# Prologue of an eight-core transformer layer: first normalization through a ScalarE root, first context splits on VectorE, loads and first projections reordered

### Which function is being tuned?

```python
def _layernorm(x, axis=-1, eps=1e-05):
    m = jnp.mean(x, axis=axis, keepdims=True)
    v = jnp.var(x, axis=axis, keepdims=True)
    return (x - m) / jnp.sqrt(v + eps)

# x: (64, 32, 256)   ctx_1024: (64, 257, 256)   16 heads of 16
q = _proj_heads(query, Wq, bq) * (1.0 / math.sqrt(D))     # query = _layernorm(x)
k = _proj_heads(key, Wk, bk)                              # key = value = ctx_1024
v = _proj_heads(value, Wv, bv)
scores = jnp.einsum('bhqd,bhkd->bhqk', q, k)
attn = jax.nn.softmax(scores, axis=-1)
out = jnp.einsum('bhqk,bhkd->bhqd', attn, v)
...
x = x + _L0_xattn_ref(_layernorm(x), ctx_1024, ctx_1024, ...)
x = x + _L0_attn_ref(_layernorm(x), ...)
x = x + _L0_ffn_ref(_layernorm(x), ...)
```

### Which lines change?

The variance of the first two tiles gets its `+ eps` on VectorE, its square root on ScalarE (`Sqrt`), and one correction step with two reciprocals on VectorE, in place of the fifteen small steps on GpSimd. ScalarE runs a `Sqrt` on a constant ahead of it and an `Exp` on a constant behind it. VectorE makes `ctx_lo` of batches 0 and 1 (a new function, `split_first_ctx`), GpSimd from batch 2 on. The identity is loaded third and the context of batch 1 sixth; the three small loads move from SyncE to ScalarE. TensorE starts with eight transposes of the identity (`keep_warm`) and projects the queries ahead of the keys of batches 0 and 1; rounding and splitting of queries and keys move ahead of those of the value weights on ScalarE and VectorE.

```diff
--- before.py
+++ after.py
@@ -86,6 +86,7 @@
 VALUE_COLS = HEAD_DIM + 1
 SUM_SLOTS = 3
 GATHER_LEAD = BPT + 2
+WARM_TURNS_FIRST = 8
 
 
 def x_slot(t):
@@ -222,6 +223,10 @@
         lk_projected, lk_rounded, lk_split, dots_ready, dots_reduced = (
             sem("xa_" + n) for n in ("lk_projected", "lk_rounded", "lk_split", "dots_ready", "dots_reduced"))
 
+        small_loaded, first_ctx_split, first_var_ready, first_root_ready, first_step = (
+            sem("xa_" + n) for n in ("small_loaded", "first_ctx_split", "first_var_ready", "first_root_ready", "first_step"))
+        FIRST_CTX = 2
+        first_root, first_quotient, first_warm = (sb("xa_first_" + n, [P, EARLY]) for n in ("root", "quotient", "warm"))
         o_selected, oT_last_copied, last_stats, last_step = (sem("xa_" + n) for n in ("o_selected", "oT_last_copied", "last_stats", "last_step"))
         last_lk_rounded, last_lk_split = sem("xa_last_lk_rounded"), sem("xa_last_lk_split")
         own_bias_scaled, v_ones_set = sem("la_own_bias_scaled"), sem("la_v_ones_set")
@@ -286,6 +291,13 @@
 
         block = ctx.enter_context(nc.Block())
 
+        def wait_ctx_split(engine, n):
+
+            if n < FIRST_CTX:
+                engine.wait_ge(first_ctx_split, n + 1)
+            else:
+                engine.wait_ge(ctx_split, n - FIRST_CTX + 1)
+
         @block.sync
         def _(sp):
             tiles = io["x"].rearrange("(t p) d -> p t d", p=P)
@@ -295,7 +307,7 @@
             def load_batch(n):
                 b = n % BPT
                 if n >= BPT:
-                    sp.wait_ge(ctx_split, n - BPT + 1)
+                    wait_ctx_split(sp, n - BPT)
                 sp.dma_start(ctx_ring[:, b], io["ctxT"][n]).then_inc(ctx_loaded[b], 16)
 
             def load_row(n):
@@ -319,14 +331,13 @@
                     sp.wait_ge(yn_ready, t - (X_SLOTS - OWN) + 1)
                 sp.dma_start(g.x[:, x_slot(t)], tiles[:, t]).then_inc(rest_loaded[t % 2], 16)
 
+            sp.dma_start(g.ident[:, :], io["ident"]).then_inc(wk_loaded, 16)
             load_batch(0)
-            sp.dma_start(g.ident[:, :], io["ident"]).then_inc(q_loaded, 16)
             sp.dma_start(wq[:, :, :], io["xa_wq"]).then_inc(q_loaded, 16)
-            for dst, src in ((bk[:, :], "xa_bk"), (bq[:, :], "xa_bq"), (head_mask[:, :], "head_mask")):
-                sp.dma_start(dst, io[src]).then_inc(q_loaded, 16)
+            load_batch(1)
             sp.dma_start(wv[:, :, :], io["xa_wv"]).then_inc(wv_loaded, 16)
             sp.dma_start(ctx_last[:, :, :], io["ctx_last"]).then_inc(wv_loaded, 16)
-            for n in range(1, BPT):
+            for n in range(2, BPT):
                 load_batch(n)
             load_x(EARLY)
             sp.dma_start(wo[:, :, :], io["xa_wo"]).then_inc(late_loaded, 16)
@@ -376,14 +387,14 @@
                 var = g.norm_moments[:, slots, kinds, 1]
                 nc.gpsimd.tensor_scalar(half_var[:, slots, kinds], var, LN_EPS, -0.5, ALU.add, ALU.mult)
                 nc.gpsimd.tensor_scalar(var_eps[:, slots, kinds], var, LN_EPS, None, ALU.add).then_inc(guess_ready, 1)
-                pool.wait_ge(guess_ready, 2 * call + 1)
+                pool.wait_ge(guess_ready, 2 * call - 1)
                 nc.gpsimd.tensor_scalar(guess[:, slots, kinds].bitcast(I32), var_eps[:, slots, kinds].bitcast(I32), -0.5, float(RSQRT_BITS), ALU.mult, ALU.add).then_inc(guess_ready, 1)
 
             def refine_rstd(call, slots, kinds):
 
                 guess_rstd(call, slots, kinds)
-                pool.wait_ge(guess_ready, 2 * call + 2)
-                count, first = 4 * NEWTON_STEPS * call, guess[:, slots, kinds]
+                pool.wait_ge(guess_ready, 2 * call)
+                count, first = 4 * NEWTON_STEPS * (call - 1), guess[:, slots, kinds]
                 v, p, r = (z[:, slots, kinds] for z in (half_var, product, g.norm_rstd))
                 for k in range(NEWTON_STEPS):
                     old = first if k == 0 else r
@@ -449,10 +460,7 @@
                 ins = nc.gpsimd.memset(v[:, n], 1.0)
             ins.then_inc(values_set, 1)
             nc.gpsimd.memset(v_last[:, :, :, :], 1.0).then_inc(values_set, 1)
-            refine_rstd(0, slice(0, EARLY), slice(0, 1))
-            split_ctx(0)
-            split_ctx(1)
-            pool.wait_ge(q_loaded, 16 * 5)
+            pool.wait_ge(small_loaded, 16 * 3)
             for c in range(CH):
                 spread_q(0, c)
                 spread_q_lo(0, c)
@@ -608,20 +616,27 @@
                 act.wait_ge(own_o_turned, o + 1)
                 nc.scalar.activation(own_oT[o][:, :, :], own_turn[o], ACT.Copy).then_inc(own_oT_copied, 1)
 
-            act.wait_ge(wk_loaded, 16)
+            for dst, src in ((bk[:, :], "xa_bk"), (bq[:, :], "xa_bq"), (head_mask[:, :], "head_mask")):
+                nc.scalar.dma_start(dst, io[src]).then_inc(small_loaded, 16)
+            nc.scalar.activation(first_warm[:, 0:1], g.ones[:, 0:1], ACT.Sqrt)
+            act.wait_ge(wk_loaded, 32)
             nc.scalar.activation(wk_hi[:, :, :], wk[:, :, :], ACT.Copy).then_inc(w_rounded, 1)
+            act.wait_ge(first_var_ready, 1)
+            nc.scalar.activation(first_root[:, :], var_eps[:, 0:EARLY, 0], ACT.Sqrt).then_inc(first_root_ready, 1)
+            nc.scalar.activation(first_warm[:, 1:2], g.ones[:, 0:1], ACT.Exp)
             round_ctx(0)
+            copy_turned(tile_area[1], xn_turned, 1, xnT, xnT_copied)
             round_ctx(1)
-            copy_turned(tile_area[1], xn_turned, 1, xnT, xnT_copied)
+            act.wait_ge(bq_ready, 1)
+            copy_q(0, first_q_area)
+            round_q(0)
+            for c in range(CH):
+                round_k(0, c)
             act.wait_ge(wv_loaded, 32)
             nc.scalar.activation(wv_hi[:, :, :], wv[:, :, :], ACT.Copy).then_inc(w_rounded, 1)
             round_ctx(2)
-            act.wait_ge(bq_ready, 1)
-            copy_q(0, first_q_area)
-            round_q(0)
-            for n in range(2):
-                for c in range(CH):
-                    round_k(n, c)
+            for c in range(CH):
+                round_k(1, c)
             for n, t, b in tile_steps():
                 copy_v(n)
                 if n + 3 < BATCHES:
@@ -699,7 +714,8 @@
                 nc.vector.tensor_scalar(to[:, :], g.x[:, x_slot(t)], g.norm_moments[:, slot, kind, 0:1], g.norm_rstd[:, slot, kind:kind + 1], ALU.subtract, ALU.mult).then_inc(done, 1)
 
             def normalize_x(t):
-                dve.wait_ge(newton_step, 4 * NEWTON_STEPS * max(1, t))
+                if t > 1:
+                    dve.wait_ge(newton_step, 4 * NEWTON_STEPS * (t - 1))
                 if t > 0:
                     dve.wait_ge(xn_turned, t)
                 normalize(t, t, 0, xn, xn_ready)
@@ -720,6 +736,24 @@
 
                 return 1 + min(t + 1, TILES - EARLY) + min(t, TILES)
 
+            def invert_first_root():
+                var, rstd = var_eps[:, 0:EARLY, 0], g.norm_rstd[:, 0:EARLY, 0]
+                dve.wait_ge(first_root_ready, 1)
+                nc.vector.reciprocal(rstd, first_root[:, :]).then_inc(first_step, 1)
+                dve.wait_ge(first_step, 1)
+                nc.vector.tensor_tensor(first_quotient[:, :], var, rstd, ALU.mult).then_inc(first_step, 1)
+                dve.wait_ge(first_step, 2)
+                nc.vector.tensor_tensor(first_quotient[:, :], first_quotient[:, :], first_root[:, :], ALU.add).then_inc(first_step, 1)
+                dve.wait_ge(first_step, 3)
+                nc.vector.tensor_scalar(first_quotient[:, :], first_quotient[:, :], 0.5, None, ALU.mult).then_inc(first_step, 1)
+                dve.wait_ge(first_step, 4)
+                nc.vector.reciprocal(rstd, first_quotient[:, :]).then_inc(first_step, 1)
+                dve.wait_ge(first_step, 5)
+
+            def split_first_ctx(n):
+                dve.wait_ge(ctx_rounded, n + 1)
+                nc.vector.tensor_tensor(ctx_lo[:, n], ctx_ring[:, n], ctx_hi[:, n].bitcast(F32), ALU.subtract).then_inc(first_ctx_split, 1)
+
             def split_q(t):
                 dve.wait_ge(q_rounded, t + 1)
                 if t > 0:
@@ -782,7 +816,7 @@
                 ins.then_inc(own_bias_scaled, 1)
 
             def normalize_y(t):
-                dve.wait_ge(newton_step, 4 * NEWTON_STEPS * (3 + t))
+                dve.wait_ge(newton_step, 4 * NEWTON_STEPS * (2 + t))
                 if t > 0:
                     dve.wait_ge(yn_turned, t)
                 normalize(t, t + Y_SLOT, 1, yn, yn_ready)
@@ -893,17 +927,23 @@
             dve.wait_ge(x_loaded, 16)
             find_stats(range(EARLY), 0, 0)
             find_moments(range(EARLY), slice(0, 1), 1)
+            dve.wait_ge(moments_done, 1)
+            nc.vector.tensor_scalar(var_eps[:, 0:EARLY, 0], g.norm_moments[:, 0:EARLY, 0, 1], LN_EPS, None, ALU.add).then_inc(first_var_ready, 1)
             dve.wait_ge(w_rounded, 1)
```

(26 more changed lines are left out.)

### What does the profiler show before the change?

The page is one execution under the profiler, slowest core; times in us unless marked ns, Lnnn a source line. Parts: engine busy times, 40 slices in busy tenths (PEclk is TensorE's granted clock), DMA queues, the critical chain, the costliest instruction groups (busy, mean ns, idle before and its releaser), DMA issues. The chain is left out here.

```text
span 686.0 us, 23741 instructions; the slowest of 8 cores (679.6 to 686.0 us)
## 1 busy us (share of the span) xinstructions
PE 629.5 (92%) x9718; PEld 563.4 (82%) x9718; DVE 465.7 (68%) x1013; ACT 402.9 (59%) x901; POOL 360.4 (53%) x564
## 2 busy tenths in 40 slices
PE   3989999999999999999999999997678899999886
PEld 3879899898988998989989988886566788888676
DVE  2555675665675756666667665569549998888766
ACT  2657767767667676677776766644431353535341
POOL 5564564564573644645646655144027568786340
PEclk9999999999999999999999999999769999999999
DMA  7352222322223222222221211000184134331000
GB/s 177 68 105 67 66 74 69 97 75 66 75 51 96 76 64 51 58 52 59 50 68 43 59 43 43 13 7 1 31 303 132 62 105 173 118 130 63 1 1 16
DMA packets 42539, 49.85 MB, mean 73 GB/s; under 512 B 24184, under 2 KB 27964, under 8 KB 42432
## 3 DMA queue, kind: packets, MB, share of 16 engines
q1 hardware_dynamic: 42432, 48.33, 25.4%
HBM read 45.94 MB, written 0.33 MB: 67 GB/s over the span
## 5 line engine op out<-in xcount | busy, mean ns | idle before, releaser
L402 POOL TENSOR_TENSOR xa_ctx_lo<-xa_ctx_ring,xa_ctx_hi 128x516 fp32r<-128x516 f32 x64 | 82.4, 1288 | 97.7 <-ACT xa_ctx_hi L539 97.7
L565 ACT ACTIVATE xa_probs<-xa_score,xa_neg_max 128x257 f32<-128x257 f32 x256 | 102.7, 483 | 31.8 <-DVE xa_neg_max L736 31.8
L731 DVE SCALAR_TENSOR_TENSOR xa_kT_lo<-xa_kbank,xa_bk,xa_kT_hi 128x258 fp32r<-128x258 f32 x128 | 61.7, 483 | 51.5 <-ACT xa_kT_hi L552 47.8
L740 DVE COPY xa_probsT<-xa_ptrans 128x512 f32<-128x512 f32 x63 | 43.5, 691 | 72.3 <-PE xa_ptrans L1080 71.9
L552 ACT ACTIVATE xa_kT_hi<-xa_kbank,xa_bk 128x258 fp32r<-128x258 f32 x128 | 61.3, 482 | 42.3 <-PE xa_kbank L1046 41.5
L1046 PE MATMUL xa_kbank<-xa_ctx_hi,xa_wk_hi 128*128 128x258 f32 x256 | 79.7, 311 | 6.7 <-issue 3.4
L736 DVE TENSOR_REDUCE xa_neg_max<-xa_score 128x2 f32<-128x514 f32 x128 | 82.0, 681 | 0.2 <-PE xa_score L1072 0.2
L1080 PE MATMUL xa_ptrans<-ident,xa_probs 128*128 128x128 f32 x508 | 76.3, 273 | 1.3 <-DVE xa_lk_lo L768 0.7
L1059 PE MATMUL xa_vbank<-xa_wv_hi,xa_ctx_hi 128*128 128x256 f32 x256 | 77.2, 302 | 0.0
L1046 PE MATMUL xa_kbank<-xa_ctx_hi,xa_wk_lo 128*128 128x258 f32 x256 | 73.5, 287 | 0.0
L1046 PE MATMUL xa_kbank<-xa_ctx_lo,xa_wk_hi 128*128 128x258 f32 x256 | 73.3, 286 | 0.0
(11 more groups left out here) (364 smaller groups left out, 1822.3 us busy)
## 6 DMA issues: line engine op xcount, KB each, us to landing
xa_ctx_ring<-in_ctxT SPq DMA_DIRECT2D x64, 258.0 KB, 3.0
mo_wv_raw<-in_mo_wv SPq DMA_DIRECT2D x16, 512.0 KB, 4.2
mo_wo_raw<-in_mo_wo SPq DMA_DIRECT2D x16, 512.0 KB, 4.3
xa_o_rows<-xa_o_part SPq DMA_DIRECT2D x248, 8.0 KB, 1.7
xa_v_last_rows<-v_last_dram SPq DMA_DIRECT2D x64, 34.0 KB
mo_wqk_raw<-in_mo_wqk SPq DMA_DIRECT2D x4, 512.0 KB, 4.6
mo_wv_raw<-in_ff_w SPq DMA_DIRECT2D x4, 512.0 KB, 3.9
x<-in_x SPq DMA_DIRECT2D x14, 128.0 KB, 2.6
```

The source lines that it names most:

```text
L402: nc.gpsimd.tensor_tensor(ctx_lo[:, n % CTX_PARTS], ctx_ring[:, n % BPT], ctx_hi[:, n % CTX_PARTS].bitcast(F32), ALU.subtract).then_inc(ct ...
L565: nc.scalar.activation(probs[:, n % 2, gr], score[:, gr, 0:KEYS], ACT.Exp, bias=neg_max[:, gr:gr + 1]).then_inc(probs_ready, 1)
L731: nc.vector.scalar_tensor_tensor(kT_lo[:, n % 2, c], kbank[c][:, 0:KEY_COLS], bk[:, c:c + 1], kT_hi[:, n % 2, c].bitcast(F32), ALU.add, AL ...
L740: nc.vector.tensor_copy(probsT[:, 1], ptrans[:, :]).then_inc(pT_copied[1], 1)
```

### How fast was the old version?

| | us |
|---|---|
| median of 3 runs | 690.04 (686.54 to 743.44) |
| the profiled execution's own time | 687.73 |
| its span, slowest core (core 4) | 686.0 |
| spans of the eight cores | 679.6 to 686.0 |
| busy on core 4: TensorE / VectorE / ScalarE / GpSimd | 629.5 / 465.7 / 402.9 / 360.4 |
| mean granted TensorE clock, per core | 0.973 to 0.986 |

### What was expected?

The prediction took TensorE's waiting in the first 22 us as the bound: first scores about 3 us earlier plus 0.5 to 1.5 us from TensorE's speed, in sum 3.7 us, turn 690.0 into 686.3 us, range 682.5 to 690.0.

### Did it help?

Change in run time: -0.3%.

| | before | after |
|---|---|---|
| median of 20 runs, us | 687.62 | 685.25 |
| ratio of the times, 95% interval | | 0.997 (0.9957 to 0.9983) |
| spans of the eight cores in the profiled execution, us | 679.6 to 686.0 | 677.1 to 687.7 |
| mean of the eight spans, us | 683.1 | 680.4 |

The change saves 0.3% of 687.6 us, 2.1 us (1.2 to 3.0 us by the interval). The ratios in this document leave out executions in which one die ran at a lower clock and the time was several per cent longer. The kernel before has a lower median here than the first three runs gave (690.04 us). The predicted 686.3 us lay 3.7 us under that first median, so the forecast saving of 3.7 us is to be compared with 2.1 us.

The account below looks back on a forecast made before the run.

Parts of the forecast that it names:

- a shift of the start should be carried to the end nearly whole: Behind the prologue: TensorE is busy for 333.55 of 340 us, so an earlier start should shorten the whole time nearly equally.
- the sum: Whole kernel: first scores about 3 us earlier plus 0.5 to 1.5 us from TensorE's own speed, together 3.7 us.
- The chain behind the landed weights: Prologue: from weights and identity in at about 5.5 us, through rounding, split, root steps and normalization, to the tile at 8.7 us.
- The term of TensorE's speed: Key passes in the prologue: eight early transposes may bring the faster rate forward by some passes, worth 0.5 to 1.5 us.
- The smaller backlog of GpSimd: Entry to the loop: GpSimd was to arrive with less work outstanding; no size was given.
- The named way to the other side: Prologue and later: late wq or batch 1 context blocks in-order ScalarE and VectorE, later load waits swallow the gain: 691 us.
- Later waits on loads swallow the gain: Behind the prologue: second half of the strongest case against the forecast, in which waits for loads use up the saving; 691 us.

### Why was the prediction right in its range and incomplete in its path?

The forecast was 686.3 us in a range of 682.5 to 690.0 us, from 690.0 us before; measured were 685.25 us against 687.62 us, ratio 0.997 (0.9957 to 0.9983). The direction was right. The saving was forecast as 3.7 us and is 2.1 us. That the time lies in the range says little, as an unchanged 687.6 us would lie in it too.

**The main cause.** Two chains of work meet near 30 us, where ScalarE rounds the projection weights of the linear attention (la_proj), and the kernel goes on when the later one is there. One is TensorE's, from the normalized tile over the first scores, which the change brings forward by 2.1 us. The other is SyncE's: VectorE copies the projected last values, SyncE stores them, and behind the store it issues a serial run of loads, with la_proj's among them. The change brings that store forward by 3.1 us (18.92 us instead of 22.04 us, mean of eight cores). The first shift alone brings nothing: with VectorE's copy put back late, the changed kernel took 688.63 us, ratio 1.0023 (1.0012 to 1.0033), though its first scores still came 1.9 us early. The second alone brings a part: with that copy moved forward and nothing else, the kernel before took 686.62 us, ratio 0.9976 (0.9956 to 0.9996), and was 1.8 us ahead at the end of the attention loop, where the whole change is 2.8 us ahead.

The table has the shifts against the kernel before along the way, and TensorE's two stops, as means of eight cores of one profiled execution each. "Loads ahead" is the changed kernel with eighteen of SyncE's loads issued ahead of its wait for the copy.

| us | before | changed | changed, copy late | before, copy early | changed, loads ahead |
|---|---|---|---|---|---|
| first maximum of the scores, first batch | 22.7 | -2.1 | -1.9 | -0.5 | -2.1 |
| second batch | 28.3 | -2.6 | -2.4 | -0.5 | -2.6 |
| third batch | 35.5 | -2.6 | +1.3 | -1.1 | -2.7 |
| fifth batch | 49.7 | -2.9 | +0.2 | -1.7 | -4.1 |
| last batch, second maximum | 451.5 | -2.8 | -0.1 | -1.8 | -4.7 |
| TensorE's stop behind la_proj | 0.5 | 0.2 | 3.6 | 0 | 0 |
| TensorE's stop near 40 us, ended behind a packet of code | 1.7 | 1.4 | 0.4 | 1.0 | 0 |
| cores whose clock fell between 32 and 52 us | 4 | 2 | 7 | 2 | 0 |

**The step that was incomplete: "a shift of the start should be carried to the end nearly whole", since TensorE is busy for 333.55 of 340 us behind the prologue.** That window began at 60 us. In the changed kernel the shift was carried, as the table shows, but only because a second chain, which the sum did not contain, moved with it. That it did was luck: the new order on VectorE brings the copy forward too, and the forecast had no word on it. Where the two were taken apart, the earlier first scores alone brought nothing, since TensorE stood 3.6 us behind la_proj.

**What happens near 40 us.** ScalarE waits there for the load of the seventh context, 1.9 us as a mean before and 2.3 us after. That wait is not what holds TensorE. On core 4 of the changed kernel ScalarE goes on at 39.62 us, but its next exponentials need a maximum that begins only at 39.83 us, because TensorE stopped within one batch's scores until 39.41 us, with no wait for another engine. The profile's DMA queues show a candidate, packets of the kind "instruction" (16 KB each), taken here as pieces of TensorE's program code. In the kernel before TensorE stops so on all eight cores, in the changed one on six, and each time it goes on 0.8 to 1.8 us behind the end of such a packet. In the kernel with the eighteen loads ahead that packet comes at 28.9 to 30.8 us on all cores, and there is no such stop; in the changed kernel it comes at 35.6 to 39.2 us on seven cores of eight. So SyncE's run reaches TensorE a second time: where its loads moved, the packet moved. That the packet is what TensorE waits for, and that loads in the DMA queues are what holds it up, is read from these times; no run isolates it.

**The terms of the sum.** The tile was to be ready at 8.7 us, 2.8 us earlier; it was ready at 9.53 us, 2.0 us earlier. The chain behind the landed weights was sized well (forecast 3.2 us, from 5.5 to 8.7 us; measured 2.67 us, from 6.86 to 9.53 us, with 0.41 us for the normalization, forecast as 0.5 us). What was mis-sized is the landing: the weights and the identity were taken as in at 5.5 us. The weights landed at 5.74 us, as before, but ScalarE now waits for the identity as well, which landed at 6.83 us, so it rounds them at 6.86 us instead of 5.77 us. The first scores were to come about 3 us earlier and came 2.1 us earlier. With the fifteen GpSimd steps back in place of the ScalarE root, the tile came at 11.19 us and the first maximum at 22.27 us; so the root is worth 1.7 us of the 2.1 us. That part of the reasoning held.

The exponential's table load that ScalarE runs behind the root takes 1.28 us in this trace, and the first context is rounded behind it, at 9.00 us instead of 7.65 us in the mean. This costs nothing on core 4, since the queries now stand ahead of the keys: behind that rounding ScalarE still waits 0.70 us for the turned tile. The Trainium skill, in ScalarE: Activation LUTs, section "What ACT_TABLE_LOAD costs", states about 1283 ns for the load and about 1380 ns more for a drain, 2.66 us for each switch of the set. The trace agrees on the load and shows no drain: on core 4 the root ends at 7.08 us and the next activation starts at 8.39 us, so the switch cost 1.31 us.

**The term of TensorE's speed did not come in.** 0.5 to 1.5 us were expected of eight early transposes, and 0.7 us or more of it is needed for the sum of 3.7 us. Without them the kernel took 685.62 us, ratio 0.997 (0.9955 to 0.9985), the same as with them, and the closer spacing of the key passes came at 15.23 us against 15.33 us. Before, it is first seen at 19.17 us, but on core 4 no key pass starts between 14.44 and 18.77 us, so these passes do not date when the rate rose there.

**The smaller backlog of GpSimd** was named without a size. GpSimd was busy for 2.16 of the 3.30 us from 18.70 us on core 4, and for all of them before. No run took this part alone.

**The named way to the other side came about in one half only.** A late context of batch 1 was to block the prologue; its rounding came near 10.8 us instead of 11.5 us on core 4, and the 0.6 us that ScalarE waited for it were ahead of its need. "Later waits on loads swallow the gain" was the right kind of risk: with the copy put back late, the load of la_proj did just that.

**Where the rest of the gain could be.** With the eighteen loads issued ahead of the wait for the copy, TensorE's stops behind la_proj and near 40 us vanished, the last maximum came 1.9 us earlier still, and the kernel took 684.68 us, ratio 0.9954 (0.993 to 0.9979). Most issues of SyncE's run take 0.42 us and more in these traces, and the eight for la_proj together 3.7 to 5.5 us. The Trainium skill, in DMA: Bandwidth & Descriptors, section "Issuing engines are not separate DMA queues", says that issuing from several engines saves only the sequencer's issue time, "which is usually small relative to the DMA itself". For these loads of 4 KB each it is not small: one lands 1.9 us (median, core 4) after its issue begins, and with the eight in series the last issue of the changed kernel's core 4 ended at 29.1 us, 5.1 us after the first began, and ScalarE went on at 30.36 us.

### What carries over to other kernels?

Before a gain at the start is carried to the end, look for the first stops behind it that end with a transfer, of data or of program code, and follow each to the engine that issues that transfer and to what this engine waited for; a serial run of loads behind one semaphore wait is a path of its own. Test such a path from both sides, with the one small event that starts it put late in the new kernel and early in the old one. Then compare one milestone per step of the loop between the kernels: the step at which a shift is lost names the stop that took it. Of two engines that stop at the same time, look which one the next work waits for. A busy share of 98% from 60 us on says nothing on what happens between 20 and 60 us.

### What did the runs show of the hardware?

A stop of TensorE can cost more than its length, as the clock may fall behind it. On core 6 of the changed kernel, TensorE was idle for 3.6 us ahead of 41.6 us; on core 7 for about 1.1 us ahead of 39.5 us. The first line is core 6's, the next is of its DMA queues from 39.0 to 40.2 us; from 28 to 39 us no packet of q8 stands in them. Then windows of TensorE (stretch, its us, busy us, granted clock, DMA share, GB/s), core 6 and then core 7:

```profile
41.63 0.58 PE L1112 MATMUL xa_score<-xa_kT_lo,xa_q_heads_hi 64*128 64x258 f32 x1 [3.62 <-issue]
```

```profile
q8 instruction: 1, 0.02, 5.0%
```

```profile
36.00:40.00 4.00, 2.00 (x18) 1.00 0.63 121
40.00:44.00 4.00, 2.37 (x72) 0.67 0.42 112
44.00:48.00 4.00, 4.00 (x19) 0.50 0.24 64
```

```profile
36.00:40.00 4.00, 2.87 (x28) 1.00 0.67 147
40.00:44.00 4.00, 4.00 (x95) 1.00 0.34 104
44.00:48.00 4.00, 4.00 (x96) 1.00 0.15 37
```

Core 6 fell to half clock (1.2 of 2.4 GHz) and ended the attention loop with its last maximum at 453.1 us, core 7 at 447.1 us. Core 6 is the slowest core, with a span of 687.7 us against 677.1 us. Four cores fell in this way before (1, 2, 3 and 4, behind stops of 1.9 to 3.4 us; those of the other four were 0.3 to 1.0 us) and two after (2 and 6, behind 2.8 and 3.6 us; the others' were at most 1.6 us) in the profiled executions. Since the time is that of the slowest core, one such core in eight is enough.

"issue" in the first line means that TensorE waited for nothing that the profile names. Before and after the change, fourteen such stops near 40 us ended 0.8 to 1.8 us behind a 16 KB packet of q8, on core 6 one that began at 39.19 us.

In the changed kernel the key passes before 14 us start 0.21 us apart, and later 0.12 us, while the granted clock reads 1.00 in both stretches. The record of the clock does not show this first slow stretch; the spacing of the passes does.
